# Graph network: row scales read from PSUM, second groups of six tiles gathered ahead, first rows requested by ScalarE

## The diff under test

Three things. Of the scalings of pass two and three, most read the scales from a copy in PSUM (`p_scale`) instead of from SBUF. Second groups (slots 6 to 11) are gathered and stored ahead for tiles 0, 4, 8, 12, 16 and 20, and not for tile 0 alone; all thirty steps of the first groups are done ahead too, none in the last stage. The first two loads of the last stage's rows are requested by ACT, and no longer by SP.

```diff
-SECOND = GS * CHUNKS - 1
+SECONDS = range(0, TILES - 4, 4)
+NS = len(SECONDS)
...
+    p_scale = p_top[:, 2 * D - TILES:2 * D]
...
 # SP
+            def load_second(t):
+                s = second_step(t)
+                sp.wait_ge(s_est[s % 3], loads_of(s, 3))
+                sp.wait_ge(s_gd, 3 * (NG * (t - 2) + 1) + 3)
+                sp.dma_start(msg_slots[t % 2][:, GS:2 * GS, :],
+                             second_rows[SECONDS.index(t), :, :].rearrange("p (j k) -> p j k", j=GS)).then_inc(s_second, 16)
...
-            load_early(0)
-            sp.wait_ge(s_est[SECOND % 3], loads_of(SECOND, 3))
-            sp.dma_start(msg_slots[0][:, GS:2 * GS, :], second_rows.rearrange("p (j k) -> p j k", j=GS)).then_inc(s_second, 16)
             for t in range(TILES):
                 if t + 1 < TILES:
                     load_early(t + 1)
+                if t + 1 in SECONDS:
+                    load_second(t + 1)
...
 # POOL
-            for n, (j, c) in enumerate(steps_of[:SECOND]):
+            for n, (j, c) in enumerate(steps_of):
...
-            gather_second()
-            store_early(*steps_of[SECOND - 1])
-            store_second()
-
-            def late(n):
...
+            for t in SECONDS:
+                gather_second(t)
+                if t:
+                    store_second(t - 4)
+                else:
+                    store_early(*steps_of[-1])
+            store_second(SECONDS[-1])
...
             for t in range(TILES):
                 pool.wait_ge(s_win[t % 3], loads_of(t, 3))
-                for g in range(1 if t else 2, NG):
-                    n = (t - 8) * (NG - 1) + g - 1
-                    if 0 <= n < (GS * CHUNKS - SECOND) * (FEW + 1):
-                        late(n)
+                for g in range(2 if t in SECONDS else 1, NG):
...
 # ACT, after message_rows of the last tile
+            act.wait_ge(s_acc, AGGS)
+            for j in range(GS):
+                s = early_step(j, 0)
+                act.wait_ge(s_est[s % 3], loads_of(s, 3))
+            act.dma_start(msg_slots[0][:, 0:GS, :], early_rows[:, 0, :, 0:G].rearrange("j p k -> p j k")).then_inc(s_g[0][0], 16)
+            s = second_step(0)
+            act.wait_ge(s_est[s % 3], loads_of(s, 3))
+            act.dma_start(msg_slots[0][:, GS:2 * GS, :], second_rows[0, :, :].rearrange("p (j k) -> p j k", j=GS)).then_inc(s_second, 16)
...
 # DVE
+                scales = p_scale if scales_in_psum(k) else row_scale[k // TILES % 2]
                 dve.tensor_tensor(a_tile[k % 3][:, lo:hi, :], a_tile[k % 3][:, lo:hi, :],
-                                  row_scale[k // TILES % 2][0:TN, lo:hi].unsqueeze(2).broadcast_to([TN, hi - lo, TN]), ALU.mult).then_inc(s_as, 1)
+                                  scales[0:TN, lo:hi].unsqueeze(2).broadcast_to([TN, hi - lo, TN]), ALU.mult).then_inc(s_as, 1)
+
+            def scales_in_psum(k):
+
+                return k > TILES and k % TILES > 1 and k not in (55, AGGS - 2, AGGS - 1)
+
+            def copy_scales(ps):
+                ch.link(dve.tensor_copy(p_scale[0:TN, :], row_scale[ps % 2][0:TN, :]))
...
                 if first_tile(k):
                     scale(k, 2)
                     scale(k + 1, 1)
+                    if ps:
+                        copy_scales(ps)
```

More of the change, by code:

```diff
@@ L109, in gnn_kernel @@
     early_rows = nc.dram_tensor("early_rows", [GS, CHUNKS, P, FEW * G], F32).ap()
-    second_rows = nc.dram_tensor("second_rows", [P, GS * G], F32).ap()
+    second_rows = nc.dram_tensor("second_rows", [NS, P, GS * G], F32).ap()
     ident = sb("ident", [P, P])
@@ L167, in gnn_kernel @@
     e_idx = early.take(P, [TILES, GS], I32)
-    e_second = early.take(P, [GS], I32)
+    e_second = early.take(P, [NS, GS], I32)
     e_f = early.take(P, [GS, TILES])
-    e_fs = early.take(P, [GS])
+    e_fs = early.take(P, [NS, GS])
     e_max = early.take(P, [GS + 1])
@@ L174, in gnn_kernel @@
     e_need = early.take(1, [GS + 1], I32)
+    x_rows = Region(sort_sb[:, :], 7 * CH * 4).take(P, [SLOTS, G])
     tot = sb("tot", [P, BINS])
@@ L270, in gnn_kernel @@
     e_win = ereg.take(P, [TILES, GS, PAY])
-    e_swin = ereg.take(P, [GS, PAY])
+    e_swin = ereg.take(P, [NS, GS, PAY])
     treg = Region(tbuf[0][:, :], T_SIZE)
@@ L398, in gnn_kernel @@
     s_est = [sem(f"early_stored{b}") for b in range(3)]
-    s_second = sem("second_group_loaded")
+    s_second = sem("second_groups_loaded")
     s_win = [sem(f"win_loaded{b}") for b in range(3)]
@@ L454, in early_step, with second_step @@
     def early_step(j, c):
-        n = j * CHUNKS + c
-        return n + (n >= SECOND)
+        return j * CHUNKS + c
+    def second_step(t):
+        return GS * CHUNKS + SECONDS.index(t)
     def early_gathered(s):
-        return 16 * sum(GS if n == SECOND else FEW for n in range(s % 3, s + 1, 3))
+        return 16 * sum(FEW if n < GS * CHUNKS else GS for n in range(s % 3, s + 1, 3))
     def slots_gathered(t, g):
@@ L466, in slots_gathered @@
             return 16 * (t // 2 + 1)
-        return 16 * GS * (t // 2 + (0 if g == 1 and t % 2 == 0 else 1))
+        loaded = len([s for s in SECONDS if s <= t and s % 2 == t % 2]) if g == 1 else 0
+        return 16 * GS * (t // 2 + 1 - loaded)
     def node_rows(t):
@@ L748, in load_early @@
                 c, i = t // FEW, t % FEW
-                if i == 0:
+                if t == 1 or i == 0:
                     for j in range(GS):
@@ L851, in extra_round @@
                 wait_alone(pool, s_xl, q * 32)
+                for s in range(GS * CHUNKS + NS - 3, GS * CHUNKS + NS):
+                    pool.wait_ge(s_est[s % 3], loads_of(s, 3))
                 for j in range(SLOTS):
-                    gather(msg_slots[0], x_win, j, s_xg)
+                    gather(x_rows, x_win, j, s_xg)
                 wait_alone(pool, s_xd, q * X_DVE)
@@ L859, in _ @@
             edges_of = by_src[0:TILES * WIN, :].rearrange("(t p j) k -> p t j k", t=TILES, j=SLOTS)
-            pool.dma_start(e_swin, edges_of[:, 0, GS:2 * GS, :]).then_inc(s_ewin[0], 16)
+            few = by_src[0:4 * NS * WIN, :].rearrange("(a b p j) k -> p a b j k", a=NS, b=4, j=SLOTS)[:, :, 0, GS:2 * GS, :]
+            pool.dma_start(e_swin.rearrange("p a j k -> p a (j k)"), few.rearrange("p a j k -> p a (j k)")).then_inc(s_ewin[0], 16)
             for n, (lo, hi) in enumerate(PARTS_OF):
@@ L866, in _ @@
                 if n == 0:
-                    pool.tensor_copy(e_second, e_swin[:, :, PAY_DST].bitcast(I32)).then_inc(s_eidx, 1)
+                    pool.tensor_copy(e_second, e_swin[:, :, :, PAY_DST].bitcast(I32)).then_inc(s_eidx, 1)
                 pool.tensor_copy(e_idx[:, lo:hi, :], e_win[:, lo:hi, :, PAY_DST].bitcast(I32)).then_inc(s_eidx, 1)
@@ L873, in gather_slot, with gather_early @@
                     in_offset=bass.IndirectOffsetOnAxis(ap=idx, axis=0)).then_inc(s_eg[s % 3], 16)
-            def gather_early(j, c, some=range(FEW)):
+            def gather_early(j, c):
                 s = early_step(j, c)
-                if s >= 3 and 0 in some:
+                if s >= 3:
                     pool.wait_ge(s_est[s % 3], loads_of(s - 3, 3))
-                for i in some:
+                for i in range(FEW):
                     gather_slot(s, i, e_idx[:, c * FEW + i, j:j + 1])
@@ L885, in store_early, with gather_second, store_second @@
                 pool.dma_start(early_rows[j, c, :, :].rearrange("p (t k) -> p t k", t=FEW), e_rows[s % 3][:, 0:FEW, :]).then_inc(s_est[s % 3], 16)
-            def gather_second():
-                pool.wait_ge(s_est[SECOND % 3], loads_of(SECOND - 3, 3))
+            def gather_second(t):
+                s = second_step(t)
+                pool.wait_ge(s_est[s % 3], loads_of(s - 3, 3))
                 for j in range(GS):
[L890 to L894, removed]
+                    gather_slot(s, j, e_second[:, SECONDS.index(t), j:j + 1])
+            def store_second(t):
+                s = second_step(t)
+                pool.wait_ge(s_eg[s % 3], early_gathered(s))
+                pool.dma_start(second_rows[SECONDS.index(t), :, :].rearrange("p (j k) -> p j k", j=GS), e_rows[s % 3]).then_inc(s_est[s % 3], 16)
             pool.wait_ge(s_eneed, 1)
             steps_of = [(j, c) for j in range(GS) for c in range(CHUNKS)]
-            for n, (j, c) in enumerate(steps_of[:SECOND]):
+            for n, (j, c) in enumerate(steps_of):
                 if c == 0:
@@ L906, in _ @@
             wait_alone(pool, s_rows, need)
-            gather_second()
-            store_early(*steps_of[SECOND - 1])
-            store_second()
-            def late(n):
-                j, c = steps_of[SECOND + n // (FEW + 1)]
-                if n % (FEW + 1) < FEW:
-                    gather_early(j, c, (n % (FEW + 1),))
-                else:
-                    store_early(j, c)
+            for t in SECONDS:
+                gather_second(t)
+                if t:
+                    store_second(t - 4)
+                else:
```

(10 more changed lines are left out.)

## What the kernel has to compute

```python
# first network: three layers
for l in range(3):
    neigh = segment_sum(h[src], dst) * inv_deg
    h = h @ Ws_self[l] + neigh @ Ws_neigh[l] + bs[l]      # relu but in the last
x = layernorm(x + h)
# second network: one message for each edge, summed by src
hs = xs @ w_in2f_s / sqrt(B);  hv = einsum(xv, w_in2f_v) / sqrt(B)
s, v = hs[idx_j], hv[idx_j]            # idx_j = dst: 128 numbers gathered for each edge
Wf = ((ssp(f_ij @ W1 + b1)) @ W2 + b2) * rcut_ij
edge = products of s, v, the angles Yr_ij and Wf
agg = segment_sum(edge, idx_i)         # idx_i = src
x = layernorm(x + small dense layers of agg)
```

## The kernel as it stood

| what | value |
| --- | --- |
| median of 3 runs | 1928.91 us (1926.17 to 1931.15) |
| profiled execution | 1926.57 us, span 1924.7 us |
| PE busy, 600 to 1100 us | 100% |
| DVE, POOL busy, 1350 to 1400 us | 26.23 us, 41.16 us of 50 |
| PE, DVE, ACT, POOL busy, 1700 to 1800 us | 95.45, 96.82, 84.15, 77.89 us of 100 |
| scaling L1590, 125x3125 | 3.41 us, x69 |
| gathers L871 (ahead) | x156, median 952 ns, longest 3665 ns |
| gathers L846 (last stage) | x294, mean 1071 ns |
| DMA of a gather L871 to landing | 2.6 us median |
| last gather for tile 3 (before its third group) | 1542.85 us |
| third group of tile 3 begins on DVE | 1548.03 us |

### Profiler output for the unedited kernel

The page is one execution under the profiler, slowest core; times in us unless marked ns, Lnnn a source line. Parts: engine busy times, 40 slices in busy tenths (PEclk is TensorE's granted clock), DMA queues, the critical chain, the costliest instruction groups (busy, mean ns, idle before and its releaser), DMA issues. The chain is left out here.

```text
span 1924.7 us, 23637 instructions
## 1 busy us (share of the span) xinstructions
PE 1855.3 (96%) x8451; PEld 1190.3 (62%) x8451; DVE 1265.3 (66%) x1837; ACT 593.1 (31%) x1380; POOL 1103.3 (57%) x1030
## 2 busy tenths in 40 slices
PE   7999999999999999999999999999998999999996
PEld 3445455555555555555555556666665888788885
DVE  5999989689953333333333344555553999899997
ACT  1466632100000000000000000011112888788884
POOL 4500000000068788788788786488887777777773
PEclk9999999999999999999999999999998999999998
DMA  4365545322233324233233224455564344444341
GB/s 153 94 197 174 191 156 188 113 79 95 71 100 114 89 76 145 88 105 102 80 96 102 80 91 159 144 195 194 189 201 137 89 113 115 121 109 106 105 116 49
DMA packets 127605, 236.72 MB, mean 123 GB/s; under 512 B 28533, under 2 KB 71135, under 8 KB 127484
## 3 DMA queue, kind: packets, MB, share of 16 engines
q1 hardware_dynamic: 93452, 179.50, 28.9%
q0 software_dynamic: 34032, 55.66, 10.9%
HBM read 159.94 MB, written 75.11 MB: 122 GB/s over the span
## 5 line engine op out<-in xcount | busy, mean ns | idle before, releaser
L1142 PE MATMUL low<-table,abuf 125*125 125x512 f16 x3750 | 844.1, 380 | 4.4 <-DVE abuf L1590 4.4
L1142 PEld LDWEIGHTS low<-table,abuf 125*125 125x125 bf16 x3750 | 505.3, 137 | 299.6 <-issue 28.1
L978 PE MATMUL mid<-wbuf,h_t 128*125 128x512 f32 x1200 | 556.4, 601 | 5.3 <-DVE st_out L1636 5.3
L841 POOL DMA_INDIRECT by_src<-scat_row,sort x416 | 482.6, 1160 | 126.0 <-issue 118.5
L846 POOL DMA_INDIRECT table<-msg_table,wbuf x294 | 314.9, 1071 | 92.4 <-issue 91.2
L978 PEld LDWEIGHTS mid<-wbuf,h_t 128*125 128x125 f32 x1200 | 215.7, 189 | 212.1 <-issue 200.6
L833 POOL TENSOR_TENSOR scat_row<-scat_row 128x64 f32<-128x64 f32 x26 | 16.0, 617 | 459.7 <-DVE sort L1759 459.2
L1643 DVE SCALAR_TENSOR_TENSOR y<-low,inv_deg,st_in 125x512 f32<-125x512 f32 x75 | 56.3, 750 | 317.6 <-PE low L1142 200.6
L1590 DVE TENSOR_TENSOR abuf<-abuf,row_scale 125x3125 bf16<-125x3125 bf16 (+3 forms) x84 | 256.4, 3058 | 1.8 <-DMA abuf<-adj 1.8
L1258 ACT ACTIVATE h_t<-mid 128x500 f32<-128x500 f32 x100 | 58.6, 586 | 582.1 <-PE mid L948 437.9
L1176 PE MATMUL low<-table,wbuf 128*125 128x256 f32 x900 | 212.5, 386 | 26.2 <-ACT table L1375 26.1
(11 more groups left out here) (217 smaller groups left out, 1651.8 us busy)
## 6 DMA issues: line engine op xcount, KB each, us to landing
abuf<-adj SPq DMA_DIRECT2D x75, 781.2 KB, 4.8
adj<-table SPq DMA_DIRECT2D x25, 781.2 KB, 4.4
states<-st_out SPq DMA_DIRECT2D x75, 256.0 KB, 2.0
st_in<-states SPq DMA_DIRECT2D x75, 256.0 KB, 4.9
early_rows<-sort POOLq DMA_DIRECT2D x30, 320.0 KB, 2.7
table<-early_rows SPq DMA_DIRECT2D x25, 384.0 KB, 6.6
by_src<-scat_row,sort POOLq DMA_INDIRECT x416
by_src<-blank SPq DMA_DIRECT2D x25, 252.0 KB, 3.4
```

The source lines that it names most:

```text
L841: pool.indirect_dma_start(out=by_src, out_offset=bass.IndirectOffsetOnAxis(ap=place_i[:, k * PIECE + j:k * PIECE + j + 1], axis=0), in_=sc ...
L978: last = pe.matmul(to[0:TN, :], h_t[i % 2][:, k, :], weights[l % 2][:, a, k, :], start=k == 0, stop=k == KC - 1)
L1142: last = pe.matmul(p_agg[k % 2][0:TN, :], a_tile[k % 3][:, a, :], table[ps % 2][0:TN, a, h, :], start=a == 0 and h == 0, stop=a == TILES - ...
```

## Expected

TensorE was taken to bound the kernel until about 1480 us, then the handover to the last stage, with VectorE and gathers. +4.8 - 5.9, about -1 us, led to a forecast of 1927.0 us, range 1919.5 to 1933.5.

## Timing with the edit

New time over old: 1.006, so slower.

The kernel after takes 1938.71 us (median of 10 runs, 1935.73 to 1941.04) where the kernel before took 1926.57 us beside it (10 runs, 1923.37 to 1931.15): a ratio of 1.006, 95% interval 1.005 to 1.0071. It is slower. The spans of the profiled executions are 1934.3 and 1924.7 us, 9.6 us apart.

What follows compares the result with a forecast made beforehand.

Steps and rivals of the forecast that it cites:

- The step that failed: Until about 1480 us TensorE is full and sets the time, so lighter VectorE or GpSimd load by itself gains nothing.
- the stall of GpSimd goes with one operand in PSUM: Third pass: scales in PSUM end the gather stall in 17 of 19 tiles, about 2.4 us each, 41 us.
- the sum for the gathers of pass three: 41 us of stalls spared against 48 us of added gathers and stores moves the last stage's first gather from 1485.1 to 1492.5.
- The short addition with two SBUF operands: VectorE's 0.68 us addition may again stall GpSimd's gathers, costing 0 to 4 us.
- The last stage: VectorE runs 4.8 us behind by the fourth tile, then 5.9 us of gather waits vanish: about -1 us.
- The first rows, requested by ScalarE: Start of the last stage: rows VectorE awaited 12.25 us arrive some 4 us earlier, but this is given back.
- The way to the other side that was named: Scaling stalls GpSimd with PSUM scales too, the 41 us stay lost, about 1965 us; slower by over 0.3% had chance 0.15.

## Review

### Why the prediction was wrong

The forecast was 1927.0 us, no change that counts; measured were 1938.71 us, beside 1926.57 us for the kernel before.

- **The main cause, which the prediction missed.** Freed from the stalls beside VectorE's scaling, GpSimd ended its scatters in pass two 62 us earlier (last start at 1120.4 and not 1182.8 us). Four loads of edge indices stand behind them. They now waited only for TensorE's last product of pass two and went out from 1173.5 instead of 1188.1 us, into the first loads of pass three. The adjacency tiles of that start landed after 13.9 and not 6.1 us, VectorE waited 13.47 instead of 6.78 us for residual rows, and TensorE stood 8.92 instead of 1.01 us and then ran a few microseconds at the low clock. Everything behind moved 9.5 us. With the change as it is and only these loads held back to their old moment the kernel took 1928.24 us, ratio 1.0007; with only the scales of pass two read from SBUF again, 1927.51 us, ratio 1.0003; the kernel before with only the scales moved to PSUM took 1934.01 us, ratio 1.0046.
- **The step that failed** is the first: "a lighter load on VectorE or GpSimd gains nothing by itself. What can move the end is when the third pass hands over to the last stage". TensorE was full, so nothing could be gained there, but the work that the lighter load set free cost 9.5 us: TensorE stood 8.92 us. The sum put the effect on the passes at nothing and had no term for it. The prediction counted stalls only in the 19 tiles of pass three in which gathers run, and didn't ask what GpSimd does in pass two, or what waits behind the scatters.
- **Right: the stall of GpSimd goes with one operand in PSUM.** Beside such a scaling of 3.40 us a gather took 0.95 us; beside one with both operands in SBUF still 3.14 us (at 1446.97 us). By the Trainium skill, page "SBUF — State Buffer", section "Who interferes with whom", a VectorE instruction with two inputs in SBUF contends with a GpSimd instruction that reads SBUF, and one with at most one input there, outside the two-port modes, does not; the trace agrees. Of the 19 long gathers of pass three two were left, as forecast.
- **Right: the sum for the gathers of pass three.** 35 gathers and six stores more against 17 stalls less were to bring the first gather of the last stage from 1485.1 to 1492.5 us. It came at 1502.6 us in the kernel after, whose pass three runs 9.5 us late: 1493.1 us without that. With the index loads held it came at 1493.06 us. Both terms came out near: 186 gathers ahead took 185.5 us where 151 took 191.5 us before, so that with 35 more of 0.95 us some 39 us were spared (forecast 41). The short addition with two SBUF operands made one gather of 1.35 us (forecast 0 to 4 us in all). The sum is a little loose: 48 less 41 is 7.0 us, where the forecast went on with 7.4, and 1927.0 us lies 1.9 us under the 1928.91 us that it started from, where the sum says about 1.
- **The last stage: right in its mechanism, its loss too small.** It was to lose 4.8 us at its start, because GpSimd's own gathers begin later, and to regain 5.9 us later on, because there are fewer of them. In the kernel after it lost 5.9 and regained 5.9: like points of the chain of work that ended last are 15.46 us late after the fourth tile, 9.58 us at the end, in a kernel whose pass three is 9.54 us late. Read in the same way, it lost 7.2 and regained 4.1 us with the index loads held, and 6.7 and 5.7 us with the scales of pass two in SBUF: a net of 0 to 3 us lost where 1 us was to be gained. The first rows, requested by ScalarE, let VectorE begin 2.7 us earlier against the end of pass three (about 4 us was forecast; that request was not tried by itself), but VectorE then waited 7.36 us at its third group, whose gathers were late. With second groups of three tiles and not six gathered ahead, and the index loads held, the like wait of 8.64 us was gone and the kernel took 1919.27 us, ratio 0.9961 to the kernel before. From the fourth tile to the last it took 347.9 us, with six tiles 347.8, before 353.7: the three further tiles gave nothing there.
- **The way to the other side that was named,** a stall of GpSimd that stays with the scales in PSUM and a time of 1965 us, did not happen: the stall went, and the kernel became slower by a way that was not named.
- Of the ratio's 1.005 to 1.0071 (10 to 14 us) the profiled executions show 9.6 us. The timed executions lose up to 4 us more. The profiled one was among the shorter of its kernel (1936.23 us); the three longest show a granted clock of 0.982 or 0.983 over the whole span, the three shortest 0.986 or 0.987, so part of the spread goes with the clock. Where in the kernel, no kept trace shows.

### What to carry to other kernels

Before making an engine faster that is off the path, list what it issues next and what that will meet: work set free early can land among the loads that the engine which sets the time is waiting for, and here one added wait put it back. When work is moved ahead of a stage, move only as much as ends before the stage can begin: here, with the index loads held, three tiles' worth gave 0.39% against the kernel before and six gave nothing.

### What the runs showed of the hardware

Loads from two engines' queues did not queue up behind each other but slowed together. With 2.6 MB of index loads requested by GpSimd (504 + 2 x 756 + 588 KB), the state loads of 256 KB that SP requests landed after 8.7 instead of 4.6 us. From 1180 to 1186 us GpSimd's queue moved 1.22 MB and SP's 0.89 MB, 355 GB/s together; in the kernel before, SP's queue alone moved 1.58 MB in the 4 us from 1180 to 1184 us. This fits the Trainium skill, page "DMA: Bandwidth & Descriptors", section "SWDGE vs HWDGE vs iDMA", by which the requests of GpSimd (SWDGE) and those of SP and ScalarE (HWDGE) feed different queues of each DMA engine and the engine takes turns between them.

A stop of TensorE of 8.92 us had a second price: the granted clock was 0.54 from 1190 to 1200 us, and eight matmuls took 3.62 us where the same eight took 1.89 us in the kernel before, at a granted clock of 1.00. That is 1.9 times as long: most of the stretch was at the lower of the two levels (1.2 and not 2.4 GHz). From 1200 to 1210 us the clock was 1.00 again.
